# The second attention of a two-layer kernel: columns read in place, first join ahead of the memsets, rank products moved, indirect DMAs paced

### Which function is being tuned?

```python
def step(carry, qkv):                       # per token, 16 heads of 32
    S_K, C_QV, G = carry
    C_prev = GAMMA * C_QV
    k_C = jnp.einsum('bhk,bhkv->bhv', k_t, C_prev)
    G = GAMMA * G + k_t[..., :, None] * k_C[..., None, :]
    S_K = GAMMA * S_K + k_t[..., :, None] * k_t[..., None, :]
    C_QV = C_prev + q_t[..., :, None] * v_t[..., None, :]
    o_t = jnp.einsum('bhk,bhkv->bhv', q_t, jnp.einsum('bhij,bhjv->bhiv', S_K, C_QV) - G)
...
x = x + ga * attention(layernorm(x) * (1 + ca) + sa)
h = layernorm(x) * (1 + cb) + sb
weights = softmax(masked(h @ gate_w.T)); top_w, top_idx = top_k(weights, 2)   # 4 live experts
x = x + gb * sum over the two experts of top_w * (silu(h @ w1) * (h @ w3)) @ w2
```

### Which lines change?

`hT`, its semaphore and `fetch` are gone: the projections read the chunk's columns of `hT_all` directly and wait for ScalarE's write of them. VectorE's `join(0)` stands ahead of the memsets. The rank products go to a corner of the bank `left`, as a group of their own, after `token_major` of step 7. GpSimd waits for the products of a given step (`behind`) before each send and before each gather; the two gathers of a chunk, so far issued one after the other behind the second `fetch`, stand apart.

```diff
@@ PE, project
+                hT = hT_all[:, b * CHUNKS + m, :]
                 if j == 0:
-                    pe.wait_ge(s_hT, m * BATCH + (b + 1))
+                    pe.wait_ge(p_hT, m * BATCH + (b + 1))
...
-                pe.matmul(proj[:, 0:P], W["q"][:, cols], hT[b][:, :], start=True, stop=True)
+                pe.matmul(proj[:, 0:P], W["q"][:, cols], hT, start=True, stop=True)
@@ PE, rank and its place
+        ranks = left[:, 3 * P + 8:3 * P + 8 + BATCH * E1_LIVE]
...
-                pe.matmul(right[:, 232:240], cst("before"), ohs[:, :, :].rearrange("p b e -> p (b e)"), start=False,
-                          stop=False, skip_group_check=True)
-                pe.matmul(right[:, 232:240], cst("ones"), cum[:, :, :].rearrange("p b e -> p (b e)"), start=False,
-                          stop=True, skip_group_check=True).then_inc(r_rank, 1)
+                pe.matmul(ranks, cst("before"), ohs[:, :, :].rearrange("p b e -> p (b e)"), start=True, stop=False)
+                pe.matmul(ranks, cst("ones"), cum[:, :, :].rearrange("p b e -> p (b e)"), start=False,
+                          stop=True).then_inc(r_rank, 1)
@@ PE, from_chunk
-                m = routed(i, k, "rank")
-                if m is not None:
-                    rank(m)
@@ PE, step, behind token_major
+                m = routed(i, k, "rank")
+                if m is not None:
+                    pe.wait_ge(s_ac, i * PER + k + 1)
+                    rank(m)
@@ DVE, ahead of the steps
+            join(0)
             for k in range(PER):
                 dve.memset(states[k][:, :], 0.0).then_inc(s_zero, 1)
...
-            join(0)
             centred(0)
@@ POOL
-            def fetch(i, b):
-                pool.wait_ge(p_hT, i * BATCH + b + 1)
-                pool.tensor_tensor(hT[b][:, None, :], hT_bc[:, b, bass.ds(i, 1), :], cst("ones")[:, None, :],
-                                   ALU.mult).then_inc(s_hT, 1)
...
+            def behind(i, k):
+                pool.wait_ge(s_right, i * PER + k - 1)
...
             def chunk(i, first=2, last=False):
                 if first >= 2:
                     ready(i - 2)
+                    behind(i, 0)
                     send(i - 2, 0, 0)
-                    pool.wait_ge(s_proj, i * PER + 4)
+                    behind(i, 1)
                     send(i - 2, 0, 1)
                 if first >= 1:
                     add(i - 1, 1)
                 if not last:
                     spread(i + 1)
+                if i + 2 < CHUNKS:
+                    behind(i, 2)
+                    gather(i + 2, 0)
                 if first >= 1:
                     deviation(i - 1)
                 if first >= 2:
+                    behind(i, 3)
                     send(i - 2, 1, 0)
-                if not last:
-                    pool.wait_ge(s_proj, i * PER + GROUPS)
-                    fetch(i + 1, 0)
                 if first >= 1:
                     products(i - 1)
                     payload(i - 1)
+                if i + 2 < CHUNKS:
+                    behind(i, 5)
+                    gather(i + 2, 1)
                 if last:
                     send(i - 2, 1, 1)
                 add(i, 0)
-                if not last:
-                    pool.wait_ge(s_proj, i * PER + 2 * GROUPS)
-                    fetch(i + 1, 1)
-                if i + 2 < CHUNKS:
-                    gather_results(pool, t, yt, slot0, i + 2, s_back)
...
                 elif first >= 2:
+                    behind(i, 6)
                     send(i - 2, 1, 1)
```

More of the change, by code:

```diff
@@ L1490, in layer1_phase @@
         J = range(GROUPS)
-        hT = [sb(f"h_hT{b}", [P, P]) for b in range(BATCH)]
         qk = [sb(f"h_qk{k}", [P, 2, P]) for k in range(PER)]
@@ L1503, in layer1_phase @@
         proj, token, left, right = pair[:, 0:512], pair[:, 512:1024], bank[4], bank[5]
-        s_zero, s_hT, s_proj, s_qkv = sem("h_s_zero"), sem("h_s_hT"), sem("h_s_proj"), sem("h_s_qkv")
+        ranks = left[:, 3 * P + 8:3 * P + 8 + BATCH * E1_LIVE]
+        s_zero, s_proj, s_qkv = sem("h_s_zero"), sem("h_s_proj"), sem("h_s_qkv")
         s_tok, s_kqt, s_ng, s_outc = sem("h_s_tok"), sem("h_s_kqt"), sem("h_s_ng"), sem("h_s_outc")
@@ L1603, in layer1_phase @@
         block = ctx.enter_context(nc.Block())
-        hT_bc = hT_all[:, :, :].rearrange("p (b c) n -> p b c n", b=BATCH)
         def unit(i, k, d):
@@ L1722, in project @@
                     enter(*enters(i, k))
-                pe.matmul(proj[:, 0:P], W["q"][:, cols], hT[b][:, :], start=True, stop=True)
-                pe.matmul(proj[:, P:2 * P], W["k"][:, cols], hT[b][:, :], start=True, stop=True)
-                pe.matmul(proj[:, 2 * P:3 * P], hT[b][:, :], W["v"][:, cols], start=True,
+                pe.matmul(proj[:, 0:P], W["q"][:, cols], hT, start=True, stop=True)
+                pe.matmul(proj[:, P:2 * P], W["k"][:, cols], hT, start=True, stop=True)
+                pe.matmul(proj[:, 2 * P:3 * P], hT, W["v"][:, cols], start=True,
                           stop=True).then_inc(s_proj, 1)
@@ L2012, in _ @@
         def _(dve):
[L2013 to L2021, removed]
             def join(c):
@@ L2046, in _ @@
             join(0)
+            for k in range(PER):
+                dve.memset(states[k][:, :], 0.0).then_inc(s_zero, 1)
+            for q in range(2):
+                dve.memset(hid[q][TAIL1:P, FULL1, :], 0.0).then_inc(f_blank, 1)
+            dve.memset(lg[:, :, :], -3.0e38).then_inc(s_zero, 1)
+            dve.memset(full[:, :], -1.0).then_inc(s_zero, 1)
+            dve.tensor_copy(cum[:, 0, :], cst("base4")).then_inc(s_zero, 1)
+            dve.wait_ge(s_zero, PER + 3)
+            dve.sem_inc(s_st, PER)
             centred(0)
@@ L2104, in ranked @@
                     dve.scalar_tensor_tensor(out=full[:, 0:E], in0=cst("iota16")[0:1, 0:E], scalar=-float(CAP1),
-                                             in1=right[0:1, 232:232 + E], op0=ALU.mult, op1=ALU.add).then_inc(s_full, 1)
+                                             in1=ranks[0:1, 0:E], op0=ALU.mult, op1=ALU.add).then_inc(s_full, 1)
                 dve.tensor_tensor(place[:, :, :, :], oh[:, :, :, :],
-                                  right[:, 232:240].rearrange("p (b e) -> p b e", b=BATCH)[:, :, None, :]
+                                  ranks.rearrange("p (b e) -> p b e", b=BATCH)[:, :, None, :]
                                   .to_broadcast([P, BATCH, 2, E]), ALU.mult).then_inc(r_place, 1)
@@ L2394, in _, with gather @@
             spread(0)
-            for b in range(BATCH):
-                fetch(0, b)
             pool.wait_ge(s_fill, 32)
             gather_results(pool, t, yt, slot0, 1, s_back)
+            def behind(i, k):
+                pool.wait_ge(s_right, i * PER + k - 1)
+            def gather(c, b):
+                n = b * CHUNKS + c
+                pool.indirect_dma_start(out=yt[:, n, :], out_offset=None, in_=t["moe0_slots"],
+                                        in_offset=bass.IndirectOffsetOnAxis(ap=slot0[:, n:n + 1], axis=0))\
+                    .then_inc(s_back[c], 16)
             def chunk(i, first=2, last=False):
```

### What did one profiled run look like?

The page is one execution under the profiler, slowest core; times in us unless marked ns, Lnnn a source line. Parts: engine busy times, 40 slices in busy tenths (PEclk is TensorE's granted clock), DMA queues, the critical chain, the costliest instruction groups (busy, mean ns, idle before and its releaser), DMA issues.

```text
span 723.2 us, 26346 instructions
## 1 busy us (share of the span) xinstructions
PE 658.2 (91%) x10918; PEld 554.7 (77%) x10918; DVE 421.7 (58%) x1384; ACT 301.9 (42%) x1017; POOL 259.7 (36%) x403
## 2 busy tenths in 40 slices
PE   5798999887589969999999999999999899999995
PEld 4466767666489858888878787878876699998995
DVE  3777777776544236575847484767664654444443
ACT  1456566532045224455435353535442353333331
POOL 2365566456500120132424342424232242222225
PEclk9799999997879989999999998999999899999998
DMA  7999000000077100000000000000130466767362
GB/s 195 314 328 238 3 3 2 3 9 23 30 203 204 48 8 4 12 4 17 9 21 7 22 8 17 12 18 11 49 115 18 143 213 199 247 206 240 139 233 58
DMA packets 50487, 65.68 MB, mean 91 GB/s; under 512 B 5169, under 2 KB 40209, under 8 KB 47425
## 3 DMA queue, kind: packets, MB, share of 16 engines
q1 hardware_dynamic: 44992, 57.22, 25.7%
q0 software_dynamic: 2912, 6.03, 2.6%
q10 hardware_dynamic: 2464, 0.76, 0.5%
HBM read 49.45 MB, written 18.87 MB: 94 GB/s over the span
## 4 chain that ended last, share of the span: by engine, by line
PE 58%; DVE 2%; issue 1%; another core or an unknown queue 1%; DMA 1%; ACT 0%; POOL 0%; SPq 0%; DVEq 0%; POOLq 0%
PE bank L1903 6%; PE quad L1761 6%; PE quad L1885 5%; PE quad L1887 5%; PE bank L1786 5%; PE pair L1723 3%; PE bank L1810 3%; PE bank L1823 2%; PE quad L1767 2%; PE pair L1725 2%; PE pair L1724 2%; PE bank L1826 2%; PE bank L1813 2%; PE pair L1748 2%; PE bank L1792 2%
## 5 line engine op out<-in xcount | busy, mean ns | idle before, releaser
L2160 DVE TENSOR_TENSOR h_masked<-quad,const 128x1536 f32<-128x1536 f32 (+2 forms) x66 | 112.5, 1704 | 69.0 <-PE quad L1767 47.4
L1997 ACT ACTIVATE f_sa<-quad 128x256 f32<-128x256 f32 (+1 forms) x115 | 40.1, 351 | 94.2 <-PE quad L1887 76.3
L2274 DVE TENSOR_TENSOR f_hid<-f_sa,quad 128x256 f32<-128x256 f32 (+1 forms) x115 | 43.0, 379 | 53.1 <-ACT f_sa L1997 51.7
L1885 PE MATMUL quad<-f_xT,wall 128*128 128x256 f32 (+1 forms) x190 | 51.1, 351 | 3.6 <-DVE f_hid L2274 3.6
L1903 PE MATMUL bank<-wall,f_hid 128*128 128x128 f32 x390 | 50.7, 277 | 1.1 <-DVE f_hid L2277 0.9
L1903 PEld LDWEIGHTS bank<-wall,f_hid 128*128 128x128 f32 x390 | 47.8, 192 | 3.6 <-DVE f_hid L2277 2.8
L2383 POOL DMA_INDIRECT moe_slots<-g_pay,g_slot x28 | 28.3, 1010 | 61.1 <-DVE g_pay L2128 42.4
L1887 PE MATMUL quad<-f_xT,wall 128*128 128x256 f32 (+1 forms) x190 | 50.1, 346 | 0.0
L1974 ACT ACTIVATE h_gT<-bank 128x128 f32<-128x128 f32 x64 | 17.7, 277 | 74.3 <-PE bank L1813 74.3
L1761 PE MATMUL quad<-h_qk 32*128 32x128 f32 x1024 | 47.7, 301 | 0.2 <-DVE h_masked L2160 0.2
L1786 PE MATMUL bank<-h_qk,h_state 32*32 32x128 f32 x1024 | 46.5, 275 | 1.3 <-issue 1.3
(11 more groups left out here) (412 smaller groups left out, 1846.2 us busy)
## 6 DMA issues: line engine op xcount, KB each, us to landing
wall<-moe_w SPq DMA_DIRECT2D x23, 1088.0 KB, 5.2
moe_slots<-blank SPq DMA_DIRECT2D x2, 2112.0 KB, 25.6
wall<-in_experts_dram SPq DMA_DIRECT2D x1, 4120.0 KB, 22.4
e_w<-in_experts_dram SPq DMA_DIRECT2D x15, 257.5 KB, 3.2
moe_slots<-blank SPq DMA_DIRECT2D x1, 1984.0 KB, 10.3
moe_slots<-e_yg SPq DMA_DIRECT2D x7, 256.0 KB, 3.8
f_xg<-moe_slots SPq DMA_DIRECT2D x12, 132.0 KB, 4.3
moe_w<-in_moe_w_dram SPq DMA_DIRECT2D x1, 1408.0 KB, 7.6
```

Of the source, the lines that this page charges most:

```text
L1885: pe.matmul(up_bank(n, f)[:, 0:s], w[:, F1 + TAIL1 + f * P:F1 + TAIL1 + (f + 1) * P], x_of(n)[:, 0:s], start=True, stop=True)
L1997: act.activation(sa[g % 3][:, 0:s], up_bank(n, f)[:, 0:s], ACT.Silu).then_inc(f_sa, 1)
L2160: dve.tensor_tensor(masked[k % 4][:, :, a * P:z * P], quad[:, :, a * P:z * P], cst("causal")[:, None, a * P:z * P].to_broadcast([P, HPG, ( ...
L2274: dve.tensor_tensor(hid[n % 2][:, f, 0:s], sa[g % 3][:, 0:s], up_bank(n, f)[:, T1:T1 + s], ALU.mult)\
```

### What were the times without the change?

| what | value |
|---|---|
| time, median of 3 (lowest to highest) | 727.14 us (726.25 to 733.96) |
| the profiled execution: time, span | 725.03 us, 723.2 us |
| granted TensorE clock, mean over the span | 0.947 |
| busy over the span: PE, DVE, ACT, POOL | 658.2, 421.7, 301.9, 259.7 us |
| instructions on PE | 10918 matmuls, 10918 weight loads |

### What happened to the run time?

New time over old: 0.971, so faster.

The changed kernel takes 706.01 us, the median of ten executions (701.66 to 711.25), beside 726.7 us for the kernel before (724.55 to 733.96). The ratio is 0.971 with a 95% interval of 0.9666 to 0.9753: about 21 us, or 2.9%, faster. The forecast of 714 us had the direction right and the gain too small by about 8 us. The profiled execution has a span of 700.6 us where the one before had 723.2. The profiled executions of this document differ by up to 18 us in the time ahead of the second attention (its first group of L1761 starts between 260.6 and 278.7 us), so whole times are compared by medians, and profiles by their steps.

What follows compares the result with a forecast made beforehand. TensorE was taken to set the pace in the second attention, at 3.85 us a usual step. From 727.1 us, 2.3 for the start and 10.5 for pacing were subtracted, giving 714 us, range 706 to 725.

Steps and rivals of the forecast that it cites:

- the long crossings from step 7 to the next chunk: Second attention, chunks 2 to 5: crossings of up to 8.98 us where 3.85 are usual, together 16.8 us too much.
- lone sends cost nothing: Second attention, outside the long crossings: single sends by GpSimd were said to stretch no step, so 0 us gain.
- The burst: Two gathers and a send in succession at the long crossings: pacing gives back up to 14 us, counted as 10.5.
- The start: Start of second attention: 1.4 us from joining before the memsets, 0.9 from dropping the column copy, 2.3 us together.
- The rank products: In the second attention's crossings, about 0.7 us each: said only to change place, with no gain counted.
- The rival: Stall belongs to place; later sends delay centring and mask 2 us in six chunks: 737 us; slower chance 0.06.

### Why was the prediction right in direction and too small?

**The main cause.** The pacing of GpSimd's indirect DMAs made the kernel faster, and did so alone. With only the DMAs paced the kernel before took 702.75 us, a ratio of 0.9722 (0.9639 to 0.9805), against 706.01 and 0.971 for the whole change. With everything changed but the pacing it took 723.84 us, a ratio of 0.997 (0.9921 to 1.002). In the steps of the traces the pacing gave back 14.1 us at the four longest crossings from step 7 to the next chunk, where DMAs stood one behind another, and 7.2 in other steps.

**What was right.** The forecast read the long crossings from step 7 to the next chunk as the place of the loss: 8.13 to 8.98 us and once 6.79, where 3.85 is usual, with two gathers and a send one behind another on GpSimd, TensorE waiting for issue (0.30, 0.33 and 0.32 us in the crossing of chunk 3) and VectorE idle before its mask. After the change each crossing takes 3.85 us.

**The step that failed: lone sends cost nothing.** The forecast said that "single sends elsewhere stretch no step", put all DMAs outside the four crossings at nothing, and so missed 7.2 us. In the kernel before a lone send that started 0.2 to 1.3 us after the first products of a step made that step 0.5 to 0.8 us longer, one just ahead of a step 0.25 to 0.28; one that started at 2.2 to 2.8 us did not. These are 5.4 of the 7.2 us (some of it the lower clock, in one step); the second gathers of chunks 0 and 1, whose crossings of 4.77 and 5.46 us stood in the table of before, are the other 1.8. The pacing returned it, as a DMA that waits for the last product of a step starts 2.97 to 3.38 us into it in the chunks 1 to 6, and such steps keep their length. For lone DMAs it was the place in the step that counted. With every DMA kept alone but moved to the middle of the step, where GpSimd was free to, the kernel took 714.13 us, and 17 DMAs at 1.2 us cost about 0.67 us each (4.51 us for a step of 3.85). A table of all steps beside the DMA's start in them would have shown this ahead of the change.

**The burst was discounted without a row to show why.** The excess of the four crossings was 16.8 us, or 14.1 without the ranks' 4 times 0.68. The forecast counted 10.5 "as parts of the fetch stalls may move to other steps". None moved: all 14.1 came back. Part of it was the clock: the crossing at full clock was 2.94 us too long, the three with a granted clock of 0.73 to 0.81 were 4.28 to 5.13 too long. TensorE paused three times between 401.7 and 403.6 us, and behind that the granted clock was 0.50, the lower of its two levels (1.2 GHz), from 405.2 to 407.0 us. After the change it stays at 1.00 through the chunks 1 to 7. Whether following one another costs more in itself is not separated: at full clock the crossing without the ranks was 2.26 us too long, and two lone DMAs in mid-step cost 1.34.

**The start was counted at more than twice its worth.** It was put at 2.3 us (1.4 for the join ahead of the memsets, 0.9 for the copy) and measured 1.0. Joining ahead of the memsets brought the centring forward by 1.3 us (5.04 to 3.77). Removing the 0.86 us copy brought nothing: from ScalarE's write to the first projection it takes 2.03 us with the copy and without it, as TensorE waits for issue in that time. The copy, which ended last by its record, was taken for what held the projection, though another wait as long stood beside it.

**The rank products did more than change place.** They were forecast as neutral. Between the products of a chunk they cost 0.68 us a crossing, behind the transposes 0.35. With the ranks put back alone two steps took 8.38 us where they take 8.05; over six crossings that is 2.0 us.

The sum from the traces is 14.1 and 7.2 for the DMAs, 2.0 for the ranks and 1.0 for the start, 24.3 us, against 22.6 between the two spans. Of the difference 1.0 is lost in the first two steps, which take 6.5 us at a mean granted clock of 0.70 where they took 5.6 at 0.88 (with GpSimd's direct loads added, the changed kernel took 5.6 there at 0.86, so this belongs to the execution), and 0.9 ahead of the attention, which begins at 252.31 us and not at 251.41. What is left, 0.2 us the other way, lies in chunk 7 and behind it.

**The rival.** The slower outcome, 737 us, asked for two things: that the stall belongs to the place and not to the burst, and that later sends hold back the centring and the mask by 2 us in six chunks. The first came half true, for the place within a step, and the paced DMAs stand outside that place. The second did not come: GpSimd had room, as the steps of a paced chunk take 3.85 to 4.75 us, the longest with the output projection, and TensorE is busy for all of 33.07 us of a chunk.

**What stays open.** Shown is that indirect DMAs halt TensorE in mid-step and single direct ones do not. Not shown is by what. The Trainium skill, in "SBUF — State Buffer", section "Who interferes with whom", says, in terms of SBUF's ports, that a DMA never contends with a compute engine. The direct loads agree: with 17 of 64 KB added in mid-step, nine by SyncE and eight by GpSimd, no step got longer. The indirect DMAs cost about 0.67 us each there, so for these the measurement decides; whether a port has a part in it no run shows. Nor is an indirect DMA the only thing that goes with such a halt. In step 2 of chunk 7 the changed kernel itself halts among the same small matmuls, and the step takes 4.75 us:

```profile
508.56 0.30 PE L1819 MATMUL bank<-h_masked,h_vt 128*32 128x128 f32 x1 [0.67 <-issue]
```

GpSimd's last DMA record ended 3.1 us before that idle began (at 504.82), while the next stage's direct loads fill the queues (249 GB/s from 497.0 to 507.7 us). The kernel before has such a halt in the same step (0.20 us at 530.92). Its cause is open too. That the halt of an indirect DMA is hidden in the second half of a step because TensorE works there on fewer and longer matmuls is a guess that no run here tests; against it speaks that in the changed kernel gathers whose record ends 0.68 us into the next step, by its 16 small matmuls (376.71 to 377.87, in the step from 377.19), cost nothing either.

### What carries over to other kernels?

Where TensorE sets the pace, set each DMA's start beside the length of the step it falls into, lone ones too; an average over the span hides a loss that depends on the place. If indirect DMAs halt it, let GpSimd wait for a signal from TensorE's stretch where they are harmless, and keep them from following one another. Do not discount an excess that you can measure, and before you credit the removal of an operation, look whether the engine behind it had another wait of the same length.

### What did the runs show of the hardware?

An indirect DMA of GpSimd (a record of 0.95 to 1.16 us) that fell in the first part of a step halted TensorE for about half a microsecond as its record ended, among small matmuls that waited for no semaphore: 486.22 to 486.82 us in the kernel before, 368.67 to 369.17 with the DMAs in mid-step. In the second of these no packet of any queue moved until the halt was over (the first after 369.4 us). The same halt was not seen with single direct 64 KB DMAs, neither from GpSimd (0.59 us, eight) nor from SyncE (0.32 us, nine); one of 0.67 us before 508.56 us stands in the kernel after with no indirect DMA within 3 us, behind a stretch of heavy direct loads. Three indirect DMAs one behind another, in the kernel after with its DMAs unpaced, lengthened two steps by 3.4 us (11.41 against 8.05), with a granted clock of 0.85 over them.
